# A two-layer graph block: another order of evaluations, maxima and GpSimd's last work, and one masking pass per tile in step 1

**Trace summary.** How to read it: one execution, slowest core, us unless ns; L and a number is a source line. 1 busy time by engine, 2 the same in 40 slices (tenths; PEclk the granted TensorE clock), 3 DMA queues, 4 the chain that set the end, 5 groups by cost and what they waited for, 6 DMA issues and landing times.

```text
span 1703.7 us, 13768 instructions
## 1 busy us (share of the span) xinstructions
PE 1162.7 (68%) x4548; PEld 807.7 (47%) x4548; DVE 1281.3 (75%) x2044; ACT 556.2 (33%) x1220; POOL 221.1 (13%) x145
## 2 busy tenths in 40 slices
PE   4788794996848999505875487419502629888887
PEld 2456573675536444203442344215402527777776
DVE  2798878777861899189797889889895366877876
ACT  3455343452212526902754275401100120111111
POOL 0000101100101002000100111011103111432320
PEclk9899897997969999856988698759856769999999
DMA  4023011011000102100110011000200000212211
GB/s 149 25 93 119 16 69 59 24 65 68 10 4 15 48 31 93 62 0 1 41 52 32 1 43 51 31 0 25 75 0 22 1 1 1 78 58 83 79 59 37
DMA packets 22567, 73.23 MB, mean 43 GB/s; under 512 B 2864, under 2 KB 10992, under 8 KB 16336
## 3 DMA queue, kind: packets, MB, share of 16 engines
q1 hardware_dynamic: 16192, 60.86, 10.1%
q10 hardware_dynamic: 4608, 6.29, 1.0%
q0 software_dynamic: 1680, 5.12, 0.9%
HBM read 63.87 MB, written 8.39 MB: 42 GB/s over the span
## 4 chain that ended last, share of the span: by engine, by line
DVE 45%; PE 25%; ACT 13%; issue 12%; POOL 2%; DVEq 1%; DMA 1%; ACTq 0%; POOLq 0%
PE pM L1240 20%; DVE junk L816 8%; ACT u L514 8%; DVE low L896 5%; DVE low L856 3%; DVE top L858 3%; PE pL L1240 3%; DVE gz L1197 3%; DVE em L898 3%; DVE ew L1181 2%; DVE nmax L794 2%; DVE em L885 2%; ACT ew L692 2%; PE pM L1350 2%; DVE ew L1212 1%
## 5 line engine op out<-in xcount | busy, mean ns | idle before, releaser
L1350 PE MATMUL pM<-ident,em 128*128 128x128 f32 x448 | 67.4, 300 | 324.2 <-DVE dinv L1057 322.4
L1240 PE MATMUL pM<-g,adjb 128*128 128x512 f32 x512 | 222.9, 592 | 0.5 <-ACT g L581 0.5
L1350 PEld LDWEIGHTS pM<-ident,em 128*128 128x128 f32 x448 | 58.5, 155 | 340.3 <-DVE dinv L1057 330.2
L549 ACT ACTIVATE emt<-pM 128x512 f32<-128x512 f32 x128 | 70.5, 595 | 442.4 <-PE pM L1350 442.3
L816 DVE SCALAR_TENSOR_TENSOR junk<-ew,cur 128x2048 uint8<-128x2048 f32 x88 | 203.9, 2371 | 5.3 <-issue 4.5
L1240 PE MATMUL pM<-r,emt 128*128 128x256 f32 x512 | 129.2, 409 | 36.8 <-ACT emt L549 36.8
L1240 PEld LDWEIGHTS pM<-g,adjb 128*128 128x128 f32 x512 | 97.1, 190 | 117.7 <-issue 115.8
L1240 PEld LDWEIGHTS pM<-r,emt 128*128 128x128 f32 x512 | 103.6, 207 | 59.8 <-ACT ta L571 26.8
L1240 PE MATMUL pM<-g,em 128*128 128x257 f32 x512 | 115.5, 382 | 14.8 <-DVE em L1188 14.8
L1240 PE MATMUL pM<-xc,emt 128*128 128x256 f32 x512 | 123.2, 395 | 3.4 <-ACT emt L549 2.4
L1240 PE MATMUL pM<-xc,adjb 128*128 128x257 f32 x512 | 119.9, 388 | 7.7 <-ACT ew L491 5.3
(11 more groups left out here) (279 smaller groups left out, 2036.4 us busy)
## 6 DMA issues: line engine op xcount, KB each, us to landing
adjb<-in_adjt SPq DMA_DIRECT2D x48, 1024.0 KB, 4.8
pu_spill<-pub ACTq DMA_DIRECT2D x16, 256.0 KB, 2.2
pub<-pu_spill SPq DMA_DIRECT2D x16, 256.0 KB, 5.1
r<-in_x SPq DMA_DIRECT2D x1, 2048.0 KB, 8.6
z_spill<-aux POOLq DMA_DIRECT2D x16, 128.0 KB, 2.1
xc<-z_spill POOLq DMA_DIRECT2D x1, 2048.0 KB, 9.7
g<-in_x SPq DMA_DIRECT2D x1, 2048.0 KB, 11.2
out_x<-ew ACTq DMA_DIRECT2D x16, 128.0 KB, 1.7
```

The lines of the kernel that those rows point to most:

```text
L549: act.activation(emt[:, 4 * c:4 * c + 4, :], pT[1 - c % 2][:, :], ACT.Copy).then_inc(s_et, 1)
L1240: return pe.matmul(out, lhs, rhs, start=(k == 0), stop=(k == n - 1))
L1350: ins = pe.transpose(pT[1 - c % 2][:, m * P:(m + 1) * P], columns(em_of(T), T, i), ident[:, :])
```

**Timings so far.**

- Median of 3 runs: 1709.4 us (1705.2 to 1710.11)
- Profiled execution: 1705.48 us, span 1703.7 us
- Busy: PE, DVE, ACT, POOL: 1162.7, 1281.3, 556.2, 221.1 us
- Chain that ended last, by engine: DVE 45%, PE 25%, ACT 13%, issue 12%, POOL 2%
- DVE busy in 720 to 800, 800 to 900, 1000 to 1100, 1200 to 1300 us: 66.87, 87.61, 90.82, 87.30 us
- The scan of the ties (line 896): 4425 ns each
- The last masking pass (line 898): 2395 ns each

**Reference program.**

```python
h = relu(layernorm(x));  x = x + L0(h, adj);  h = relu(layernorm(x));  x = x + L1(h, adj)      # x: 2048 x 256

def L0(X, S):                                # two steps, P_NUC = 0.9
    S = S + eye(n);  Rf = S / rowsum(S);  Rb = S / colsum(S)[:, None];  Xf = Xb = Xa = X
    for s in range(2):
        logits = (Xa @ W1) @ W2 @ (Xa @ W3).T                # 2048 x 2048
        idx = argsort(-logits, axis=1)                       # stable: ties in order of the column
        csum = cumsum(softmax(sorted logits))
        keep = the first (sum(csum < 0.9) + 1) of each row in that order
        A = softmax(where(keep, logits, -inf))
        Xf, Xb, Xa = Rf @ Xf, Rb @ Xb, A @ Xa
        Z = Z + Xf @ U1[s] + Xb @ U2[s] + Xa @ U3[s]
    return layernorm(X + Z) * gamma + beta

def L1(x, adj):                              # gated attention over the edges of adj
    h = x @ W_sa;  e = where(adj != 0, exp(-leaky_relu(s_left[:, None] + s_right[None, :])), 0)
    x_a = (e / rowsum(e)) @ h;  x_b = adj @ (x @ W_gcnb) + b
    return sigmoid(sigmoid(..Wa) * x_a + sigmoid(..Wb) * x_b)
```

**Modification.** It has three parts. ScalarE's evaluations are put ahead of copies that they stood behind, and VectorE's row maximum ahead of the check and of the probes. GpSimd sums the last flags before it starts its loads for the second layer, and adds `beta` to x in two halves between the last additions. In step 1, for all but the last two tiles, the mask at the threshold and the later dropping of ties become one pass: the difference to the threshold is written as a 16-bit integer (far values saturate), ties are those where it is zero, their scanned ranks in units of 1/2048 are added to it, and one pass keeps what lies under the quota. What is missing of a row's mass is now judged from the ties' count instead of the masked sum.

```diff
@@ -13,6 +13,7 @@
     F32 = mybir.dt.float32
     F16 = mybir.dt.float16
     I32 = mybir.dt.int32
+    I16 = mybir.dt.int16
     ALU = mybir.AluOpType
     ACT = mybir.ActivationFunctionType
     AX = mybir.AxisListType
@@ -54,6 +55,7 @@
     MANTISSA, EXPONENT = math.frexp(RATIO ** (0.5 - EVALS))
     LOW_BITS = (125.0 + EXPONENT + 2.0 * MANTISSA - math.log2(RATIO)) * 2.0 ** 23
     HALVINGS = 42
+    SIDE = -2.0 ** 40
     LEAD = 6
 
     ctx = ExitStack()
@@ -141,6 +143,8 @@
         xb = sb("xb", [P, G4], I32)
         thr = sb("thr", [P, EVALS])
         fjunk = u3[:, :, :].rearrange("p a n -> p (a n)").bitcast(mybir.dt.uint8)[:, 0:2 * N].rearrange("p (a n) -> p a n", a=2)
+        unit = sb("unit", [P, 2 * G4])
+        quota = sb("quota", [P, 2 * G4])
         low0 = sb("low0", [P, G4])
         cur = sb("cur", [P, 2 * G4, 2])
         lo = sb("lo", [P, 2 * G4, 2])
@@ -415,7 +419,7 @@
             pool.wait_ge(s_zld, 16)
             for j in range(LEAD):
                 z_s(j)
-            for k in range(NP - 1):
+            for k in range(NP):
                 any_flag(NP + k)
                 if k < NP - 2:
                     if k > 0:
@@ -433,11 +437,13 @@
                              (bab[:, 0:1], ba_d.partition_broadcast(P)), (bab[:, 1:2], bb_d.partition_broadcast(P))]:
                 pool.dma_start(dst, src).then_inc(s_l1w, 16)
             pool.wait_ge(s_x2, 16)
-            pool.tensor_tensor(x_again, x_again, beta[:, :].rearrange("p (a n) -> p a n", a=1).to_broadcast([P, NT, D]),
-                               ALU.add).then_inc(s_xb2, 1)
-            any_flag(2 * NP - 1)
             for u in range(NT - 5, NT):
                 z_a(u)
+                if u in (NT - 4, NT - 3):
+                    h = (u - NT + 4) * NT // 2
+                    pool.tensor_tensor(x_again[:, h:h + NT // 2, :], x_again[:, h:h + NT // 2, :],
+                                       beta[:, :].rearrange("p (a n) -> p a n", a=1).to_broadcast([P, NT // 2, D]),
+                                       ALU.add).then_inc(s_xb2, 1)
 
             rsqrt_guess(1)
             rsqrt_guess(2)
@@ -665,20 +671,28 @@
                     exps(NT + G4)
 
             exps(NT + G4 + 1)
+            evals(NT + G4, 0, EVALS)
             s_scaled(0)
             exps(NT + G4 + 2)
+            evals(NT + G4 + 1, 0, EVALS)
             s_scaled(1)
+            evals(NT + G4 + 2, 0, EVALS // 2)
             exps(NT + G4 + 3)
-            for t in range(LEAD - G4, LEAD):
-                s_scaled(t)
-                evals(NT + G4 + t - (LEAD - G4), 0, EVALS)
+            s_scaled(2)
+            evals(NT + G4 + 2, EVALS // 2, EVALS)
+            evals(NT + G4 + 3, 0, EVALS // 2)
+            s_scaled(3)
+            evals(NT + G4 + 3, EVALS // 2, EVALS)
+            s_scaled(4)
+            s_scaled(5)
             for u in range(NT):
                 kept_columns(NT + u, 0, 4)
                 if u + 2 * G4 < NT:
                     exps(NT + u + 2 * G4)
+                    evals(NT + u + 2 * G4, 0, EVALS // 2)
                 a_scaled(u)
                 if u + 2 * G4 < NT:
-                    evals(NT + u + 2 * G4, 0, EVALS)
+                    evals(NT + u + 2 * G4, EVALS // 2, EVALS)
                 if u + LEAD < NT:
                     s_scaled(u + LEAD)
 
@@ -898,6 +912,51 @@
                 link(dve.scalar_tensor_tensor(em_of(T), tie, ties[:, c:c + 1], em_of(T), ALU.is_lt, ALU.mult,
                                               accum_out=kept[:, c:c + 1]))
 
+            def ranked():
+
+                return junk[:, :, :].rearrange("p a n -> p (a n)").bitcast(F16)
+
+            def rank_ties(T):
+
+                c, b = col(T), T % G4
+                rank = low[:, 0:N // 2].bitcast(F16)
+                side = low[:, N // 2:N].bitcast(I16)
+                link(dve.tensor_scalar(side, ew_of(T), tf[:, c:c + 1], SIDE, ALU.subtract, ALU.mult))
+                link(dve.tensor_scalar(ranked(), side, 0.0, 1.0 / N, ALU.is_equal, ALU.mult))
+                link(dve.tensor_tensor_scan(rank, ranked(), ranked(), 0.0, ALU.add, ALU.max))
+                dve.scalar_tensor_tensor(mass[:, c:c + 1], rank[:, N - 1:N], unit[:, c:c + 1], above[:, b:b + 1], ALU.mult, ALU.add)
+                link(dve.tensor_tensor(ranked(), rank, side, ALU.add))
+
+            def keep_ranked(T):
+
+                c = col(T)
+                if T % NT < NT - 2:
+                    dve.wait_ge(s_emu, NCH * (T - 1))
+                link(dve.scalar_tensor_tensor(em_of(T), ranked(), quota[:, c:c + 1], ew_of(T), ALU.is_lt, ALU.mult, accum_out=kept[:, c:c + 1]))
+
+            def flag_ranked(k):
+
+                T = 2 * k
+                C, B = parts(T, 2)
+                f = flags[:, k % 2, :]
+                link(dve.tensor_scalar(qa[:, B], tf[:, C], TOP, -BIG, ALU.is_gt, ALU.mult))
+                link(dve.tensor_tensor(mass[:, C], mass[:, C], qa[:, B], ALU.add))
+                link(dve.tensor_tensor(f[:, 0:2], mass[:, C], target[:, C], ALU.is_lt))
+                link(dve.tensor_tensor(f[:, 0:2], f[:, 0:2], short[:, C], ALU.mult))
+                dve.tensor_copy(f[:, 2:4], f[:, 0:2])
+                dve.tensor_copy(f[:, 4:6], f[:, 0:2])
+                link(dve.tensor_tensor(f[:, 6:7], f[:, 0:1], f[:, 1:2], ALU.add))
+                dve.nop().then_inc(s_fl, 1)
+
+            def keep_ranked_pair(k):
+
+                T = 2 * k
+                rank_ties(T)
+                keep_ranked(T)
+                rank_ties(T + 1)
+                flag_ranked(k)
+                keep_ranked(T + 1)
+
             def halve(T, chain):
 
                 link, mark, done, fresh = chain
@@ -907,11 +966,11 @@
                     dve.nop()
                     fresh()
 
-            def missing(T, chain):
+            def missing(T, chain, found=kept):
 
                 link, mark, done, fresh = chain
                 C, B = parts(T, 1)
-                link(dve.tensor_tensor(again[:, 0:1], kept[:, C], target[:, C], ALU.is_lt))
+                link(dve.tensor_tensor(again[:, 0:1], found[:, C], target[:, C], ALU.is_lt))
                 link(dve.tensor_tensor(again[:, 0:1], again[:, 0:1], short[:, C], ALU.mult))
                 link(dve.tensor_copy(is_lo[:, B], again[:, 0:1]))
 
@@ -919,7 +978,7 @@
 
                 link, mark, done, fresh = chain
                 C, B = parts(T, 1)
-                missing(T, chain)
+                missing(T, chain, mass if NT <= T < 2 * NT - 2 else kept)
                 if s == 1:
                     link(dve.tensor_copy(cur[:, C, 0], hi[:, C, 0]))
                 link(dve.tensor_tensor(qb[:, B], hi[:, C, 0], tf[:, C], ALU.min))
@@ -1006,6 +1065,9 @@
                     settle(cur, T, G4, main)
                 else:
                     settle(hi, T, G4, main)
+                    C = parts(T, G4)[0]
+                    dve.tensor_scalar(unit[:, C], tf[:, C], float(N), None, ALU.mult)
+                    link(dve.tensor_scalar(quota[:, C], ties[:, C], 1.0 / N, None, ALU.mult))
 
             def keep_pair(s, k):
 
@@ -1097,17 +1159,18 @@
                     half = (last if s == 0 else ROUNDS) // 2
                     rounds = [range(half * h + 1, half * (h + 1)) if s == 0 or h == 0 else range(half + 1, ROUNDS) for h in range(2)]
                     for h in range(2):
-                        keep_pair(s, k + h)
                         if s == 0:
+                            keep_pair(s, k + h)
                             probe_round(s, T, half * h, lambda latest: check_pair(s, k + h, latest))
                         else:
-                            drop_ties(T - G4 + 2 * h, main)
-                            drop_ties(T - G4 + 2 * h + 1, main)
+                            keep_ranked_pair(k + h)
+                            if more:
+                                row_max(T + G4 + 2 * h)
                             check_pair(s, k + h)
                         release_pair(s, k + h)
                         if s == 1:
                             probe_round(s, T, half * h)
-                        if more:
+                        elif more:
                             row_max(T + G4 + 2 * h)
                         elif s == 0 and h == 1:
                             qk_low(1, 0, qk_banks[0])
@@ -1120,7 +1183,10 @@
                     dve.nop()
                     fresh()
                 k = (S0 + NT) // 2 - 2
-                keep_pair(s, k)
+                if s == 0:
+                    keep_pair(s, k)
+                else:
+                    keep_ranked_pair(k)
                 keep_pair(s, k + 1)
                 if s == 0:
                     inverse_sums()
@@ -1131,8 +1197,6 @@
                     qk_low(1, 3, qk_banks[1])
                 else:
                     T = 2 * k
-                    drop_ties(T, main)
-                    drop_ties(T + 1, main)
                     check_pair(s, k)
                     release_pair(s, k)
                     drop_ties(T + 2, main)
```

(2 more changed lines are left out.)

**Predicted.** VectorE was taken to set the pace in step 1, idling mostly for others' order of work. Savings of 30 + 11 + 10 + 18 + 20 - 10, about 79 us, gave 1630 us, range 1600 to 1668.

**After the run.** Run time went down by 5.1%.

The changed kernel takes 1620.84 us (median of 4 runs, 1617.34 to 1623.62) against 1707.7 us for the kernel before (median of 4): the ratio is 0.949, 95% interval 0.9465 to 0.9516. That is 86.9 us less by the medians.

The account below looks back on a forecast made before the run.

Parts of the forecast that it names:

- a sum of 79 us: Whole kernel: 30 + 11 + 10 + 18 + 20 - 10, about 79 us saved, chance 0.92 of faster.
- the orders: Step 1: 30 us from first evaluations, 11 us from later evaluations and maxima, 20 us from GpSimd's end.
- the masking at 18 us: Step 1 tiles: 18 us from passes plus 10 us from waits before masks, less 10 us for late flags.
- 30 us of the 37.4 us wait: VectorE before the first group using evaluations: starting them before the early scaling copies saves about 30 us of 37.4 us.
- 11 us for evaluations: VectorE's other 13.7 us of evaluation waits: most goes, as evaluations leave the attention copy and maxima precede probes; 11 us.
- 18 us of passes: VectorE, 14 of 16 tiles: a masking pass goes, a 16-bit compare comes; 1.1 to 1.7 us per tile, some 18 us.
- 10 us of waits before masks: VectorE's 12.3 us wait for transposes before a mask moves behind the scan and mostly vanishes: 10 us.
- 10 us for flags: Deduction in step 1: flags now come only a few microseconds before their check, so 10 us in all is taken off.
- The pass prices: New masking on VectorE: 16-bit compare at 0.7 to 1.3 us for a 2.38 us pass; difference and rank addition 1.3 us each.
- GpSimd's end: forecast 20 us: End of step 1: last additions, awaited by TensorE's last tiles, begin at 1331 us, could at 1309 us; about 20 us back.
- The way to slower: Integer passes take 2.38 us and early evaluations hold up scaling copies TensorE awaits: near 1725 us; chance of slower 0.04.

**Why the prediction was right, and which of its terms were not.**

**The main cause.** The change is 86.9 us faster mostly because of order: ScalarE's evaluations and GpSimd's last flags and additions, which VectorE and TensorE wait for, no longer stand behind other work. ScalarE's first evaluations are the largest part, 34.4 us; the shorter masking is the smallest. Each part was undone by itself in the changed kernel, which takes 1620.84 us:

| Undone | time, us | worth, us |
|---|---|---|
| ScalarE's first evaluations before the scaling copies | 1655.22 | 34.4 |
| GpSimd's last flags before the loads and the addition of beta | 1647.8 | 27.0 |
| evaluations and row maxima of the later groups ahead | 1641.46 | 20.6 |
| the one masking pass | 1628.76 | 7.9 |

The four add up to 89.9 us against the measured 86.9 us. They are not independent all the same: about 10 of the 20.6 us are row maxima that fill the time before flags which only the new masking makes late, and no kernel with both undone was run. The forecast, 1630 us in a range of 1600 to 1668, came from a sum of 79 us. That it came so near was partly luck: the orders were put at 61 us and measured 82.0 us, the masking at 18 us and measured 7.9 us, and these errors partly cancelled.

**The first evaluations: forecast 30 us of the 37.4 us wait, measured 34.4 us.** In the kernel before ScalarE began them at 658.05 us, behind three scaling copies, of which the first two waited 15.61 and 14.05 us for TensorE; now it begins at 610.73 us, right behind the second tile's exponentials:

```profile
658.05 2.00 ACT L514 ACTIVATE u<-aux,thr 128x2048 uint8<-128x2048 f32 x1
```

```profile
610.73 2.00 ACT L520 ACTIVATE u<-aux,thr 128x2048 uint8<-128x2048 f32 x1
```

With that part put back alone VectorE waits 37.1 us in one piece before its first guess, and its idle time at the later checks of the flags does not get shorter (41.2 us against 41.0 us). TensorE, whose products wait for those copies, did not become the new limit: from 600 to 1240 us VectorE waits for none of its work.

**The later order: forecast 11 us for evaluations, measured 20.6 us with the row maxima.** The 13.7 us of waits before the second and third group went altogether; with this part put back alone 12.8 us of them return. The forecast did not see that a row maximum of 2.3 us put ahead of the check of the flags also covers part of the wait there: without it VectorE's idle time at the checks grows from 41.0 to 51.3 us.

**The masking: forecast 18 us of passes and 10 us of waits before masks, less 10 us for flags, so 18 us in all; measured 7.9 us.** Here the forecast was off by a factor of two. The pass prices were right: the 16-bit compare, put at 0.7 to 1.3 us, takes 0.72 us in place of a pass of 2.38 us (of the two bounds only the upper stood in a row of the kernel before). VectorE is busy 13.5 us less with the new masking than with the old one in the same order, and not 18 us: small instructions come with it that the forecast did not price, 3.3 us for the mass from the ties' count the largest group.

The term that was too small is the cost of the flags, 10 us. The old masking wrote its flags before the dropping of ties, some 19 us before VectorE checks their sum; the new one writes them only one masking pass, and in four of seven pairs a row maximum, before the check. The way through GpSimd takes 10.7 us from VectorE's last flag instruction to the release (801.32 to 811.99 us in the changed kernel). So VectorE now idles 41.0 us at the checks, 16.1 us more than with the old masking in the same order and 20.4 us more than in the kernel before. The 20.6 us of the kernel before passed though each sum was ready 11 us or more ahead of its check, so at most the increase is owed to the late flags. And the 10 us before masks were counted for the masking, though the new order had already halved them: with the old masking in the new order only 6.1 us are left.

That this idle time lies on the path was shown by moving the check behind three passes of the first probe round: the kernel takes 1612.24 us, and 11.6 us of the 41.0 us are left. The full gain did not come, because the later release brought 23.2 us of waits for evaluations and logits. With the old masking the same move costs 30.6 us: there 26.8 us of such waits come, and the masks wait 28.4 us instead of 6.1 us for the transposes of tiles released too late. What a masking pass is worth thus depends on the order it stands in: 7.9 us in one, 47.1 us in the other.

**GpSimd's end: forecast 20 us, measured 27.0 us.** The delay of the last additions was read rightly and put a little low: with GpSimd's loads and the whole addition of beta ahead of the last flags again, and nothing else changed, the kernel takes 1647.8 us, and TensorE stands idle for 25.15 us before the products that wait for the additions, against 1.58 us in the changed kernel. That is 23.6 us. What was not counted is TensorE's clock behind such idle time: the 16 products then take 6.26 us instead of 3.69 us. The clock shows most plainly in the kernel before. There TensorE stood idle for 26.5 us, and the 16 products that followed took 6.71 us at a granted clock of 0.54, near the 1.2 GHz level; in the changed kernel the corresponding products take 3.69 us at 1.00, the 2.4 GHz level. Each engine's columns are busy us and instructions, and behind them stand the granted clock, the share of the DMA engines and GB/s. The kernel before, then the changed one:

```profile
1335.80:1342.60 6.80, 6.73 (x18) 5.40 (x19) 6.77 (x16) 0.41 (x1) 0.52 (x1) 0.54 0.01 2
```

```profile
1253.80:1257.60 3.80, 3.77 (x19) 3.32 (x20) 3.77 (x2) 0.38 (x1) 3.80 (x2) 1.00 0.02 4
```

That is 3.0 us, and 2.6 us with GpSimd's end put back alone. There the 16 products two tiles earlier also take 5.86 us instead of 5.18 us. Together these are 23.6 + 2.6 + 0.7, about 26.8 us, and so nearly all of the 27.0 us. Within the 23.6 us lies an addition on GpSimd that took 2.95 us beside VectorE's passes and takes 0.63 us in the changed kernel.

**The way to slower did not come.** It needed integer passes at the price of a full pass, 2.38 us, and early evaluations that hold up TensorE. The passes take 0.72 us (16-bit to 16-bit), 1.35 us (f32 to 16-bit) and 1.22 us (two 16-bit inputs). The Trainium skill, "VectorE: DVE Perf Modes", in its tier table, has 693, 1227 and 1224 ns for such passes with bf16 and f32 operands of the same 2048 elements; the trace agrees within about 10%, with integers among the operands.

**What to carry to other kernels.**

Where an engine that is mostly busy idles in a few long pieces, look at what stands ahead of the awaited work in the other engine's order: moving 32 instructions on ScalarE was worth 34.4 us without making any of them faster. When a pass is merged, look also at what its early result started: here an early flag hid a 10.7 us way through GpSimd, and merging the pass uncovered it. Undoing each part by itself in the changed kernel shows whether a sum that came out right did so for the right reasons.

**What the runs showed of the hardware beyond that.**

GpSimd's addition to half of x takes 8.65 us in the changed kernel, nearly what the whole took before (8.79 us, with VectorE idle for all of it). VectorE's activity at that time:

```profile
1253.91 4.83 DVE L910 TENSOR_TENSOR_SCAN low<-junk 128x2048 f16<-128x2048 f16 x1
1258.78 5.38 DVE L911 TENSOR_TENSOR junk<-low,junk 128x2048 f16<-128x2048 f16 x1
1264.20 2.61 DVE L912 SCALAR_TENSOR_TENSOR ew<-junk,ties,ew 128x2048 f32<-128x2048 f16 x1
```

The product takes 5.38 us instead of 1.23 us. The times fit one engine standing still while the other works: the addition shows 8.65 us from 1254.42; the scan ends at 1258.74, from there to the addition's end at 1263.07 are 4.33 us, about half of 8.79 us; and from there to the product's end at 1264.16 are 1.09 us. The second half fits too: the next pass ends at 1266.81 us, and the addition of 6.59 us beside it 4.40 us later, at 1271.21 us. The Trainium skill, "SBUF — State Buffer", "Who interferes with whom", states that a VectorE instruction with two inputs in SBUF and a GpSimd instruction that reads SBUF take turns for whole instructions, and the trace agrees with it. No run here took the overlap away by itself.

Much of the way of the flags through GpSimd is the time before the sum starts. In the first seven pairs of the changed kernel 6.2 to 7.7 us pass between VectorE's last flag instruction and the start of the sum (801.32 to 807.56 us in the second pair), and the profile shows no wait in them. The eighth sum, which follows directly on the seventh, starts 0.27 us behind its flags (1236.26 to 1236.53 us):

```profile
807.56 0.49 POOL L374 PARTITION_ALL_REDUCE flagi<-flags  x1 [25.32 <-issue]
```

```profile
1236.53 0.48 POOL L374 PARTITION_ALL_REDUCE flagi<-flags  x1 [0.86 <-DVEq L1091]
```

Additions that follow a sum or the loads, and for which the profile shows no other wait, also start only 7.0 to 7.7 us behind them (815.12 and 1251.99 us, for example). So GpSimd's late start goes with a change to another kind of work; what it is spent on no run here shows.
